# Attention stack on one core: scale and residual sum on POOL, evacuation on ACT, one bank of values per 16 heads, three ring banks, a new task order

## The edit

The scaling by the reciprocal goes from DVE to POOL. The residual sum of the attention, which read PSUM on DVE, becomes a copy from PSUM to SBUF on ACT ("evacuate") and an addition in SBUF on POOL. The addition of epsilon goes from POOL to DVE. PV is one task for both halves, in one bank instead of two, and the bank saved makes the ring three. `probs` has four buffers instead of three; `turned`, `rec` and `onorm` have two instead of one. Wo and the transpose of the maxima become column-tiled matmuls (4 and 2 of them). The first group's Q stacks are sent by ACT's queue; its fixed rows need no transfer. x is loaded by group, and the first K projection no longer waits for the value weights. All task times are new, and 100 and more single tasks have times of their own.

```diff
-PROBS, MAXIMA = 3, 3
+PROBS, MAXIMA = 4, 3
-BK_S, BK_T, BK_PV, BK_RING, RING = 0, 2, 4, 6, 2
+BK_S, BK_T, BK_PV, BK_RING, RING = 0, 2, 4, 5, 3
 PE_STAGES = {
-    "S": ("half", -5.79), "T": ("half", 0.52), "PV": ("half", 1.52),
-    "max transpose": ("unit", -3.37), "wo": ("unit", 4.13),
+    "S": ("half", -4.89), "T": ("half", 0.17), "PV": ("unit", 2.6),
+    "max transpose": ("unit", -2.02), "wo": ("unit", 4.63),
...
 DVE_STAGES = {
-    "maximum": ("half", -5.47), "turn": ("unit", 2.77), "reciprocal": ("unit", 2.86), "scale": ("unit", 2.87),
-    "turn back": ("unit", 2.96), "residual": ("unit", 4.42), "statistics": ("unit", 4.43), "aggregate": ("unit", 4.78),
+    "maximum": ("half", -4.04), "turn": ("unit", 3.74), "reciprocal": ("unit", 3.94), "turn back": ("unit", 4.24),
+    "statistics": ("unit", 6.22), "aggregate": ("unit", 6.27), "epsilon": ("group", 12.33), "normalize": ("group", 14.03), ...
...
+MOVED = {
+    ("PE", "F2a", 10): 65.77, ("PE", "F2a", 11): 75.01, ("PE", "F2b", 10): 66.15, ("PE", "F2b", 11): 75.69, ("PE", "FX", 10): 61.86,
...
# values, on PE
-                pe.wait_ge(exp_done, n + 1)
...
-                    if u >= 2:
-                        pe.wait_ge(turn_done, u - 1)
...
+                pe.wait_ge(exp_done, 2 * u + 2)
...
+                if u >= 1:
+                    pe.wait_ge(turn_done, u)
+                for h in range(2):
+                    for odd in range(2):
+                        for c in range(4):
+                            last = mm(ps[32 * c:32 * c + 32, BK_PV, h * S:(h + 1) * S],
...
# max transpose and wo, on PE
-                    nc.tensor.transpose(bank(stage, n)[0:48, 0:S // 2].bitcast(BF16),
-                                        nparts[:, n % 2, :, :, :].rearrange("p a n i -> p (a n i)"), identb[:, :])\
-                        .then_inc(ring_ready, 1)
+                    mm(bank(stage, n)[0:32, 0:S], heads[:, 0:32], identb[:, :], start=True, stop=True,
+                       tile_position=(0, 0), skip_group_check=True)
+                    mm(bank(stage, n)[32:48, 0:S], heads[:, 32:48], identb[:, :], start=True, stop=True,
+                       tile_position=(0, 32), skip_group_check=True).then_inc(ring_ready, 1)
...
-                    mm(bank(stage, n)[:, 0:D], onT[:, n % 2, :], w[:, layer * WL + WO:layer * WL + WO + D],
-                       start=True, stop=True).then_inc(ring_ready, 1)
+                    for c in range(4):
+                        last = mm(bank(stage, n)[32 * c:32 * c + 32, 0:D], onT[:, n % 2, 32 * c:32 * c + 32],
+                                  w[:, layer * WL + WO:layer * WL + WO + D], start=True, stop=True,
+                                  tile_position=(0, 32 * c), skip_group_check=True)
+                    last.then_inc(ring_ready, 1)
# K of group 0, on PE
-                        pe.wait_ge(ld_w, 32)
-                        pe.wait_ge(ld_x, 16)
+                        pe.wait_ge(ld_w, 16)
+                    if layer == 0:
+                        pe.wait_ge(ld_x[g], 16)
# ACT
+                elif stage == "evacuate":
+                    g, b = n // GB, n % GB
+                    act.wait_ge(ring_ready, ready("wo", n))
+                    if g >= 2 and b == 0:
+                        act.wait_ge(norm_done, normalized("normalize", g - 2))
+                    nc.scalar.activation(rsum[:, g % 2, b, :], bank("wo", n)[:, 0:D], ACT.Copy).then_inc(act_freed, 1)
# POOL
+                elif stage == "scale":
+                    pool.wait_ge(rec_done, n + 1)
+                    if n >= 2:
+                        pool.wait_ge(back_done, n - 1)
+                    gp.tensor_tensor(onorm[:, n % 2, :].rearrange("p (n h d) -> p h n d", h=2, d=DK), ..., ALU.mult).then_inc(scale_done, 1)
+                elif stage == "residual":
+                    g, b = n // GB, n % GB
+                    pool.wait_ge(act_freed, nth("ACT", ACT_FREES, ("evacuate", n)))
...
+                    gp.tensor_tensor(rsum[:, g % 2, b, :], rsum[:, g % 2, b, :], res[:, GB * (g % NG) + b, :], ALU.add).then_inc(resid_done, 1)
```

More of the change, by code:

```diff
@@ L38 @@
 R_BOSA, R_G, R_B, R_BO, ROWS = 0, 1, 5, 9, 12
-BK_S, BK_T, BK_PV, BK_RING, RING = 0, 2, 4, 6, 2
+BK_S, BK_T, BK_PV, BK_RING, RING = 0, 2, 4, 5, 3
+TRANSFERS = {"K": ("K stack", "K mask"), "Q": ("Q stack", "Q fixed")}
 LEAD = 6
@@ new lines @@
+    "max transpose": ("unit", -2.02), "wo": ("unit", 4.63),
+    "K": ("group", -16.12), "A": ("group", -14.23), "X": ("group", -12.64), "Q": ("group", -12.34), "V": ("group", -10.33),
+    "FX": ("group", -18.96), "H0": ("group", -17.77), "H1": ("group", -18.12), "H2": ("group", -17.73), "H3": ("group", -18.08),
+    "F2a": ("group", -16.12), "F2b": ("group", -15.51)}
+ACT_STAGES = {
+    "Q stack 0": ("group", -15.15), "Q stack 1": ("group", -8.43), "Q stack 2": ("group", -10.88),
+    "Q stack 3": ("group", -10.23), "Q stack 4": ("group", 9.61), "Q stack 5": ("group", -9.9),
+    "exp": ("half", 0.2), "max rows": ("unit", -2.13), "evacuate": ("unit", 4.24),
[3 rows of a table added]
@@ new lines @@
+DVE_STAGES = {
+    "query mask": ("group", -18.53),
+    "maximum": ("half", -4.04), "turn": ("unit", 3.74), "reciprocal": ("unit", 3.94), "turn back": ("unit", 4.24),
+    "statistics": ("unit", 6.22), "aggregate": ("unit", 6.27), "epsilon": ("group", 12.33), "normalize": ("group", 14.03), "last rows": ("group", 140.18),
+    "K rest": ("group", -14.89), "Q full": ("group", -11.34), "Q rest": ("group", -10.59),
+    "F sum": ("group", -14.81), "F statistics": ("group", -13.94), "F epsilon": ("group", -13.78), "F normalize": ("group", -12.98)}
@@ L65 @@
 POOL_STAGES = {
-    "max parts": ("unit", -5.25), "deviation": ("group", 9.81), "gain": ("group", 11.56), "offset": ("group", 13.47),
-    "K part 2": ("group", -15.69), "Q rest": ("group", -13.51), "Q part 2": ("group", -12.3),
-    "F deviation": ("group", -17.82), "F gain": ("group", -17.07), "F offset": ("group", -13.09)}
+    "blank": ("group", -184.26), "ones": ("group", -180.37), "zeros": ("group", -49.56), "stack ones": ("group", -82.11), "residual rows": ("group", 3.85),
+    "max parts": ("unit", -1.7), "scale": ("unit", 4.35), "residual": ("unit", 6.33), "deviation": ("group", 14.14), "gain": ("group", 16.46), "offset": ("group", 19.26),
@@ L69 @@
+    "K part 2": ("group", -10.26), "Q rest": ("group", -9.63), "Q part 2": ("group", -7),
+    "F deviation": ("group", -13.36), "F gain": ("group", -7.89), "F offset": ("group", 0.04)}
 SP_STAGES = {
-    "max stack": ("unit", -3.89), "store": ("group", 17.35), "K mask": ("group", -17.51), "Q fixed": ("group", -12.99),
[4 rows of a table removed]
-ONCE = {
[L76 to L84, removed]
@@ L86 @@
-MOVED = {("DVE", "Q full", 0): -16}
+    "x load": ("group", -23), "mask load": ("group", -156.75), "residual load": ("group", -2.06), "context load": ("group", -26.09),
+    "max stack": ("unit", -2.47), "store": ("group", 186.89), "K mask": ("group", -11.65), "Q fixed": ("group", -14.7),
[4 rows of a table added]
+ONCE = {
+    "DVE": {"identity": -125.29, "key mask": 19.6, "bias row 0": -0.57, "bias row 1": 16.14, "bias row 2": 10.9},
+    "POOL": {"exponent": -57.09, "offsets": 17.89},
+    "PE": {"bias row 0": -2.11, "bias row 1": 15.56, "bias row 2": 9.67},
+    "SP": {"rows": -4.6, "keys": 10.12, "weights": 1.79}}
@@ new lines @@
+MOVED = {
[14 rows of a table added]
+    ("ACT", "X", 11): 78.2, ("ACT", "evacuate", 43): 91.83, ("DVE", "F epsilon", 10): 67.91, ("DVE", "F epsilon", 11): 77.81,
+    ("DVE", "F normalize", 10): 68.46, ("DVE", "F normalize", 11): 78.22, ("DVE", "F statistics", 10): 67.24, ("DVE", "F statistics", 11): 76.96,
+    ("DVE", "F sum", 10): 67.06, ("DVE", "F sum", 11): 76.68, ("DVE", "K rest", 9): 56.8, ("DVE", "K rest", 10): 66.84,
+    ("DVE", "K rest", 11): 74.49, ("DVE", "Q rest", 10): 70.92, ("DVE", "Q rest", 11): 80.57, ("DVE", "aggregate", 45): 97.73,
+    ("DVE", "normalize", 1): 22.65, ("DVE", "normalize", 2): 29.61, ("DVE", "normalize", 4): 44.75, ("DVE", "normalize", 5): 52.4,
+    ("DVE", "normalize", 6): 61.28, ("DVE", "normalize", 7): 68.84, ("DVE", "query mask", 2): -4.29, ("DVE", "query mask", 3): 3.36,
+    ("DVE", "turn back", 43): 91.03, ("POOL", "F deviation", 10): 68.78, ("POOL", "F deviation", 11): 78.98, ("POOL", "F offset", 11): 85.15,
+    ("POOL", "K part 2", 1): -5.69, ("POOL", "K part 2", 3): 12.09, ("POOL", "K part 2", 7): 46.62, ("POOL", "K part 2", 10): 68.26,
+    ("POOL", "Q rest", 7): 46.3, ("POOL", "gain", 4): 47.7, ("POOL", "offset", 4): 49.33, ("POOL", "offset", 5): 56.48,
+    ("POOL", "residual", 1): 9.14, ("POOL", "residual", 3): 12.49, ("POOL", "residual", 43): 92.75, ("POOL", "scale", 5): 14.46,
[5 rows of a table added]
+    ("SP", "residual load", 0): -2.27, ("SP", "residual load", 1): 7.85, ("SP", "residual load", 2): 13.55}
@@ L100, in groups_of @@
         return range(2 * NG, GROUPS)
+    if stage == "Q fixed":
+        return range(STACKS, GROUPS)
+    if stage == "normalize":
```

(137 more changed lines are left out.)

93 lines of the change are left out of this document (40 added, 53 removed), and 32 rows, old and new, of tables (ACT_STAGES, MOVED, SP_STAGES).

## What the kernel has to compute

```python
# x: (16, 128, 128) f32, ctx the same; 16 heads of 8; masks are all ones in the data
def mha(q_in, kv_in, mask, ...):
    q, k, v = linear(q_in), linear(kv_in), linear(kv_in)          # each split into 16 heads
    scores = einsum('bhqd,bhkd->bhqk', q, k) / sqrt(8)
    scores = where(mask == 0, -1e9, scores)
    out = einsum('bhqk,bhkd->bhqd', softmax(scores), v)
    return linear(merge_heads(out), wo, bo)

x = layernorm(x + mha(x, x, mask_qk))                             # layer 0
x = layernorm(x + mha(x, ctx, mask_k))                            # layer 1
x = layernorm(x + linear(relu(linear(x, w1)), w2))                # feed forward
x = layernorm(x + mha(x, ctx, none))                              # layer 2
return x
```

## Baseline

| | |
|---|---|
| median of 3 runs | 342.25 us (340.59 to 345.8) |
| the profiled execution | 341.21 us, span 339.4 us |
| PE busy (matmul) | 271.6 us, 80% |
| PE weight load (overlaps) | 158.9 us, 47% |
| DVE busy | 259.5 us, 76% |
| ACT busy | 162.9 us, 48% |
| POOL busy | 156.9 us, 46% |
| chain of waits, by engine | PE 47%, DVE 35%, issue 10%, ACT 4%, POOL 1%, DMA 1% |

### Profiler output for the unedited kernel

One profiled execution on the slowest core, in us unless ns is written; L12 is line 12 of the kernel. 1 busy time (PEld: TensorE's weight loads), 2 busy tenths in 40 slices (PEclk: granted clock), 3 DMA queues, 4 the chain that ended last, 5 costly groups with the idle time before them and its releaser, 6 DMA issues.

```text
span 339.4 us, 9534 instructions
## 1 busy us (share of the span) xinstructions
PE 271.6 (80%) x3718; PEld 158.9 (47%) x3718; DVE 259.5 (76%) x580; ACT 162.9 (48%) x237; POOL 156.9 (46%) x309
## 2 busy tenths in 40 slices
PE   2727797889999999988889789888968979676780
PEld 0403244345455445555556554655745555544450
DVE  4426447978778879899985885877598586999965
ACT  1403144344455446574665456355546635554560
POOL 9418265264536236454371545257165334725341
PEclk9958789999999999997999899979999995999997
DMA  7499656013433043232420231122023012310111
GB/s 225 132 249 273 125 154 212 21 52 94 121 97 91 19 116 82 58 97 60 115 76 15 71 96 37 46 68 77 17 80 104 19 51 66 88 53 5 36 35 31
DMA packets 32516, 29.40 MB, mean 87 GB/s; under 512 B 5528, under 2 KB 31320, under 8 KB 32216
## 3 DMA queue, kind: packets, MB, share of 16 engines
q1 hardware_dynamic: 32184, 28.46, 30.8%
q10 hardware_dynamic: 288, 0.33, 0.4%
HBM read 8.20 MB, written 1.05 MB: 27 GB/s over the span
## 4 chain that ended last, share of the span: by engine, by line
PE 47%; DVE 35%; issue 10%; ACT 4%; POOL 1%; DMA 1%; SPq 0%; POOLq 0%; DVEq 0%; ACTq 0%
DVE negm L624 14%; PE ps L427 8%; PE ps L389 6%; PE ps L488 5%; PE ps L512 4%; PE ps L410 4%; DVE norm L597 4%; PE ps L385 4%; PE ps L406 4%; PE ps L482 4%; DVE turned L628 3%; DVE onorm L635 3%; PE ps L507 3%; PE ps L453 2%; DVE onT L643 2%
## 5 line engine op out<-in xcount | busy, mean ns | idle before, releaser
L528 ACT ACTIVATE probs<-ps 128x1024 f32<-128x1024 f32 x96 | 98.1, 1021 | 85.5 <-PE ps L410 85.5
L624 DVE TENSOR_REDUCE negm<-ps 128x8 f32<-128x1024 f32 x96 | 116.0, 1208 | 14.6 <-PE ps L389 13.1
L427 PE MATMUL ps<-probs,vst 128*32 128x128 f32 x1536 | 63.4, 284 | 0.0
L389 PE MATMUL ps<-kst,qst 64*128 64x128 bf16 x768 | 39.7, 225 | 13.0 <-DVE negm L624 12.9
L756 POOL CAST nparts<-negm 128x16 bf16<-128x16 f32 x48 | 10.6, 221 | 75.2 <-DVE negm L624 75.2
L427 PEld LDWEIGHTS ps<-probs,vst 128*32 128x32 f32 x1536 | 36.9, 111 | 10.6 <-issue 0.8
L389 PEld LDWEIGHTS ps<-kst,qst 64*128 64x128 bf16 x768 | 22.7, 97 | 40.4 <-issue 23.5
L410 PE MATMUL ps<-qst,kst 64*128 64x128 bf16 x768 | 38.9, 222 | 1.8 <-ACT probs L528 1.3
L410 PEld LDWEIGHTS ps<-qst,kst 64*128 64x128 bf16 x768 | 23.9, 96 | 25.2 <-issue 21.4
L385 PE MATMUL ps<-mqk,identb 128*128 128x512 bf16 x64 | 20.7, 406 | 15.1 <-issue 8.3
L628 DVE STREAM_TRANSPOSE turned<-ps 128x256 f32<-128x256 f32 x48 | 21.4, 445 | 10.5 <-PE ps L427 9.8
(11 more groups left out here) (80 smaller groups left out, 442.6 us busy)
## 6 DMA issues: line engine op xcount, KB each, us to landing
kst<-partK SPq DMA_DIRECT2D x72, 128.0 KB
qst<-partQ SPq DMA_DIRECT2D x72, 128.0 KB
norm<-in_mask_qk SPq DMA_DIRECT2D x4, 256.0 KB, 5.3
res<-in_x_tok SPq DMA_DIRECT2D x4, 256.0 KB, 4.0
w<-in_weights SPq DMA_DIRECT2D x1, 1024.0 KB, 10.0
ct<-in_ctx_t SPq DMA_DIRECT2D x4, 256.0 KB, 3.9
hid<-in_mask_k SPq DMA_DIRECT2D x1, 1024.0 KB, 5.5
out<-fin SPq DMA_DIRECT2D x4, 256.0 KB, 2.4
```

The source lines that it names most:

```text
L389: last = mm(ps[:, BK_S + a, i * S:(i + 1) * S], q[64 * a:64 * a + 64, 4 * h + i, tok], k[64 * a:64 * a + 64, 4 * h + i, tok], start=not ma ...
L427: last = mm(ps[32 * c:32 * c + 32, BK_PV + u % 2, h * S:(h + 1) * S], vst[g % STACKS][:, 2 * b + h, 128 * odd + 32 * c:128 * odd + 32 * c ...
L528: nc.scalar.activation(probs[:, n % PROBS, :, :, :].rearrange("p a i q -> p (a i q)"), ps[:, BK_T:BK_T + 2, :].rearrange("p a e -> p (a e) ...
L624: v.tensor_reduce(negm[:, u % MAXIMA, :, 4 * h:4 * h + 4], ps[:, BK_S:BK_S + 2, :].rearrange("p a (i k) -> p a i k", i=4), AX.X, ALU.max, ...
```

## A guess before measuring

TensorE and VectorE take turns as the limit: TensorE in layer 0, both nearly in layers 1 and 2. Gains of 13, 3 and 3 us, less under 1 at the tail, make 19: 342 - 19 = 323 us, range 310 to 336.

## On the chip

The kernel now needs 9.4% less time.

The changed kernel takes 310.24 us (309.63 to 311.55, 4 runs) against 343.38 us (340.59 to 345.8, 4 runs): ratio 0.9065, 95% interval 0.8988 to 0.9142. It is 33 us faster, 9.3%; 323 us was forecast.

A forecast was written before the change was run, and what follows sets the result against it.

The forecast's parts named there:

- VectorE in layers 1 and 2: Layers 1 and 2: 32 x 0.62 = 20 us off VectorE count only until TensorE holds; two thirds taken, 13 us.
- In layer 0 only TensorE's share counts: Layer 0, TensorE busy 66.7 of 70 us: only its saving on Wo shortens the kernel, 16 x 0.17 = 3 us.
- the 70 us that the forecast read: Profile stretch in layer 0 where TensorE was busy 66.7 us, so it was taken as the limit there.
- TensorE's gain: Wo in every unit: eight column-tiled passes take about 0.29 us instead of 0.46, 0.17 us less, 8 us in all.
- a risk (one bank, a longer wait): Values in a single bank: each PV must wait for the turn of the unit before, which could make TensorE wait.
- The start: Start of kernel, TensorE busy 8.0 of 22 us: earlier first projection and second queue for Q stacks bring 3 us.
- The tail: End of kernel: two more hand-overs per unit (DVE to POOL to DVE, ACT to POOL) lengthen it by under 1 us.
- The idle time before the residual sum: VectorE waiting for Wo before the residual sum: most of 19.8 us of idling goes with the sum.
- The way it could have been slower: Every unit: longer POOL chain and single values bank make TensorE wait 0.5 us, giving 358 us; chance of slower 0.09.

## Afterwards

### Why the prediction was right, and where its steps were off

**The main cause.** The direction was right. That 310.2 us lies inside the range of 310 to 336 us, by 0.2 us, is luck: 19 us were forecast and 33 came. The largest part of the gain is VectorE's relief: with the scaling and the residual addition put back on it alone the kernel took 330.1 us, 20 us more. There VectorE was charged with 9.0 us that the kernel before did not have, so the relief itself is worth 15 to 19 us (an estimate: 30.7 us less work, at 0.5 to 0.6 us each). With the values in two stretches again the kernel took 317.3 us (7 us more), with Wo and the transpose of the maxima as single matmuls 316.2 us (6 us by the medians, 4 by the ratios). With all three put back and only order, banks, buffers, loads and the copy on ACT new it took 336.9 us, 1.7% under the kernel before.

By stages the forecast gave 3 us at the start, 3 in layer 0, 13 in layers 1 and 2, and under 1 lost at the tail. The profiles show 2.5, 9.4, 20.1 and 1.6 lost.

**VectorE in layers 1 and 2: of 20 us taken off it two thirds count, 13 us. The share was right.** Putting the two tasks back cost 14.2 us there for 23.4 us more of VectorE's time, 0.6 for each. But 17.1 us less of VectorE's time is what the change brought there, so its part of the 20.1 us is about 10 us (an estimate from that rate). The price of the undo holds waits that the forecast did not have: beside POOL the tasks took 0.54 and 0.36 us on VectorE, against 0.34 and 0.28 in the kernel before.

**"In layer 0 only TensorE's share counts", 3 us: the step that failed.** Layer 0 went from 97.9 to 88.5 us, 9.4 us. TensorE was busy 95% in the 70 us that the forecast read, but 93% over the whole of layer 0: it was idle 7.0 us, and in the changed kernel 1.1 us. With VectorE's work back, layer 0 took 93.4 us, so 4.9 us hang on an engine that was read as having no say. TensorE's own share was 2.5 us for the values in one stretch and 1.8 us for Wo and the transpose, and with all three put back layer 0 took 95.5 us, 2.4 us under the kernel before.

**TensorE's gain was sought in Wo alone, and from a wrong reason.** It was priced as passes that become cheaper, 0.46 to 0.29 us. But eight column-tiled passes and the one matmul of full width both take 0.22 us behind a task of their own kind. What is saved is a change of tiling between the values and Wo, nothing to 0.20 us a unit by what comes next; that the forecast's 0.17 us lies in that span is luck. The merging of the values was only seen as a risk (one bank, a longer wait). It took a stretch of 1.01 us instead of two of 0.57, and was worth 7 us. No gain of TensorE's was counted in layers 1 and 2, where putting back the two stretches cost 2.4 us, and Wo and the transpose 4.6 us (in a profile with the lower clock there, 0.94 against 0.97, so at most that).

**The start, 3 us: near, 2.5.** The first exponential starts at 42.1 us instead of 44.6. The earlier projection and the second queue were not undone by themselves, so which of them brought it is open. In the changed kernel POOL's blanking of buffers lies on the chain of waits, 0 to 42.5 us:
```profile
11.11 5.48 POOL qst L889 x3
...
16.69 1.16 POOL partK L874
```
The third part of the first K is made only at 16.7 us, behind it.

**The tail, under 1 us longer: it is 1.6 us,** 10.3 to 11.9 us behind the last exponential. Putting the scaling and the addition back on VectorE gave 0.7 us of it.

**The idle time before the residual sum, 19.8 us, was counted as going with it.** VectorE no longer waits for Wo there, but its idle time is 80.2 us after 79.9: the wait went to the scores. No term of the sum rested on it.

**The way it could have been slower did exist.** The forecast's 358 us by a longer chain through POOL was not what happened: Wo waited 4.3 us in all for the turned-back values, after 3.4 us in the kernel before. With the old order under the same division the kernel took 477.5 us, and Wo waited 119.1 us.

### What to carry to other kernels

Where two engines are both close to the limit, work taken from either shortens the kernel. Each microsecond of VectorE's was worth about 0.6 us in layers 1 and 2, and 0.35 us (4.9 us for 14.1) in layer 0, where TensorE was over 90% busy; check the idle time of the whole stage before an engine is written off. Put tasks of equal tiling next to each other, and price a matmul together with its neighbours: part of its time is the change from one tiling to the next. A hand-over to a third engine needs a new order of tasks on every engine that waits for it: the same division cost 167 us with the wrong places. An undo can cost more than the change gained, when the work comes back beside another engine that holds it up.

### What the runs showed of the hardware

- A stretch of column-tiled f32 matmuls costs about 0.13 us over its passes: 16 passes took 0.57 us, 32 took 1.01 us, 8 more right behind took 0.22 us.
- Wo (f32, 128 x 128 x 128) took 0.22 us as one matmul behind a task of full width and 0.42 us behind column-tiled ones; as four column tiles (eight passes) it took 0.22 us behind column-tiled ones. The task of full width behind it took more after the tiles: the mask's 0.54 instead of 0.43 us, the projection's 1.06 instead of 0.86.
- A VectorE operation with two SBUF inputs stood until POOL's operation on 128x512 elements was done: 0.89 us instead of 0.29 beside one of 1.16 us, and 28 of 96 such operations in that run. On POOL the same scaling took 0.405 us and never more than 0.409.
- The same 4054 matmuls kept TensorE busy for 251.3 us at a mean granted clock of 0.945, and for 313.0 us at 0.795 in the kernel whose Wo waited in every unit.
